# Local layers in one stage each, token mix on scaled weights, and joins folded into the stages ahead of them

## The chip, the cores and the metric

The kernel runs on one core of a Trainium2 chip. The metric is the time of one execution in microseconds (us); all data stand in HBM when it starts, and the output is written back to HBM. The engines are TensorE (PE in the rows; PEld are its weight loads), VectorE (DVE), ScalarE (ACT), GpSimd (POOL) and SyncE (SP), which issues the transfers. Each has its own queue of instructions, worked off in order, and they wait for each other on semaphores.

## The reference

Eight sublayers stand in a chain, each followed by `x = layernorm(x + sublayer(x))`. The change is in the second half of it. In short:

```python
# windowed layers: twice this, x of 4 sequences x 512 tokens x 128 in the kernel's layout
h = shift_token(x)                      # channels 64..127 come from the token before
q, k, v = split(h @ wqkv)               # 8 heads of 64
q, k = rotary_xpos(l2norm(q) * qs, l2norm(k) * ks)
x = x + local_attention(q, k, v) @ wo   # windows of 64 keys and the one before
h = shift_token(x)
h = (h - mean(h)) / sqrt(var(h) + 1e-5) * ln_g + ln_b
a, g = split(h @ w1 + b1)               # 341 hidden channels each
x = x + (a * gelu(g)) @ w2 + b2
# linear attention
out = rmsnorm(attn @ Wout.T + bout, gout)
# token mix
xr = mu_r * x + (1 - mu_r) * x_prev;  xk = mu_k * x + (1 - mu_k) * x_prev
out = sigmoid(xr @ W_r.T) * (square(relu(xk @ W_k.T)) @ W_v.T)
```

Behind them stand the gated delta rule over 8 heads of 128 (`delta_gates`, `delta_rule`) and 32 experts.

## The kernel before, in words

The residual stream stays on the chip: `core.x_tok` holds 16 tiles of 128 tokens with tokens in rows, `core.branch` what a sublayer adds, `core.xn_chan` the operand of the next sublayer with channels in rows. A group is the four tiles of one sequence. All arithmetic is fp32; PSUM has eight banks of 512 columns.

The program is a chain of stages. Each is a block with a program per engine, and the next one starts when all engines are through. A sublayer is one stage, and a stage made by `join` (L108) stands between two of them: it adds the branch, takes mean and variance on VectorE (`bn_stats`, `bn_aggr`), the root on GpSimd, normalises on VectorE, transposes on TensorE and copies to `xn_chan` on ScalarE. The class `Tail` (L396) does the same steps inside a sublayer's stage; full attention and the delta rule use it already.

`windowed_layers` runs, per layer, `local_attention` (L1907), a join with token shift and layer norm (`local_sum`), `gated_gelu` (L2285) and another join (`gelu_sum`, for the last layer `sum3`). In `local_attention` the order of work is written out by hand: `windows` goes over 20 windows, and in window w each engine does stage s of tile w - s, for five stages: projection and rotation, transposes of q and k, scores and softmax, transposes of the shares and products with v, output projection. Each engine has its own list (`window(w)`), in which pieces of different tiles alternate; GpSimd's list is the rotation of k of one tile and the power -0.5 of its norms (`root`), ScalarE's ends a tile with `copy_out` to `branch`. The lines that the rows name: L1992 and L1999 multiply with cosine and sine, L2005 adds, L2012 scales with the norm (on VectorE for q, on GpSimd for k), L2025 is the norm's root, L2225 the norm's sum, L2252 copies transposed shares.

`linear_attention` (L1541) is written out over four batches with lags of one and two (`for at in range(B + 2)`). `token_mix` (L1816) is a hardware loop (`Fori`) of two turns over two batches each: it mixes the token with the one before on VectorE, multiplies with tokens in rows, and squares on VectorE. `delta_rule` (L2498) goes over windows of head and sequence; heads 1 to 6 are a hardware loop, heads 0 and 7 are written out. `Ahead` (L80) loads a stage's weights long before it.

## Time and profile before

| what | value |
|---|---|
| median of 3 runs | 2583.38 us (2582.77 to 2584.91) |
| profiled execution, its own time | 2583.61 us |
| its span, first to last instruction | 2581.8 us |
| TensorE busy | 2345.7 us, 91% of the span |
| VectorE, ScalarE, GpSimd busy | 1705.7, 1379.6, 599.6 us |
| mean granted clock of TensorE | 0.938 |
| layer 0: attention, join, gated GELU, join | 208.9, 20.1, 36.1, 13.5 us |
| layer 1: attention, join, gated GELU, join `sum3` | 210.6, 19.8, 36.0, 21.2 us |
| linear attention, join `sum4` | 67.3, 14.7 us |
| token mix, join `sum5` | 24.7, 14.7 us |
| gates and delta rule | 20.5, 773.8 us |

The stages start at 976, 1255.7, 1543.3, 1625.3 and 1685.2 us of the span (layer 0, layer 1, linear attention, token mix, delta rule). In the rows below, a timeline row reads: start in us, length in us, engine, line, operation, output<-inputs, shapes, number of instructions merged, and in brackets the idle time ahead of it with what ended it. A row of a stretch reads: from:to, length, then busy us with count for PE, PEld, DVE, ACT and POOL, the clock that TensorE was granted as a share of its 2.4 GHz, and the transfers' share and rate.

### The profile page before, as it was taken

How to read it: one execution, taken by the hardware profiler on the slowest of the kernel's cores; microseconds unless marked ns; L12 is line 12 of the kernel's file. 1: busy time of each engine (PE TensorE's matmuls, PEld its weight loads, DVE VectorE, ACT ScalarE, POOL GpSimd, SP SyncE). 2: the span in 40 equal slices, each digit the busy share in tenths (PEclk: the TensorE clock that was granted, in tenths of full speed). 3: DMA queues.
4: the chain of work that ended last, by engine and by line, in shares of the span. 5: the costliest groups of instructions: out<-in, count | busy, mean ns of one | idle time of the engine just before them, and what ended most of it. 6: DMA issues, size and time to landing. Idle time of an engine off the chain costs nothing. (4 is left out here: it accounts for less than half of the span.)

```text
span 2581.8 us, 44841 instructions
## 1 busy us (share of the span) xinstructions
PE 2345.7 (91%) x14697; PEld 1589.2 (62%) x14697; DVE 1705.7 (66%) x3758; ACT 1379.6 (53%) x3649; POOL 599.6 (23%) x557
## 2 busy tenths in 40 slices
PE   7998997999999998997799865479999999999877
PEld 4555664454444444665366534368888888888754
DVE  3666544676766777994599746657777677777634
ACT  5775222777777766884488624234444444444322
POOL 0000001000000007761576412123333232332300
PEclk9999998999999998998799976689999999999969
DMA  4100000000000000000000000001001001001000
GB/s 144 31 1 1 13 20 6 5 5 4 4 4 4 4 0 1 1 2 3 2 2 1 3 1 1 0 35 38 23 17 37 21 17 38 28 10 39 1 1 16
DMA packets 22722, 37.67 MB, mean 15 GB/s; under 512 B 5633, under 2 KB 15905, under 8 KB 20545
## 3 DMA queue, kind: packets, MB, share of 16 engines
q1 hardware_dynamic: 22592, 36.06, 4.2%
q8 instruction: 68, 1.11, 0.2%
q14 instruction: 62, 0.50, 0.1%
HBM read 34.87 MB, written 1.18 MB: 14 GB/s over the span
## 5 line engine op out<-in xcount | busy, mean ns | idle before, releaser
L810 DVE TENSOR_REDUCE full_neg_max<-psum 128x2 f32<-128x1024 f32 x128 | 156.7, 1225 | 96.8 <-PE psum L653 96.8
L2721 PE MATMUL psum<-delta_inverse,delta_defect 128*128 128x128 f32 x1280 | 177.4, 282 | 3.7 <-ACT delta_defect L2848 3.4
L760 ACT ACTIVATE full_probs<-psum,full_neg_max 128x512 f32<-128x512 f32 x256 | 174.6, 692 | 2.1 <-DVE full_neg_max L810 2.1
L2710 PE MATMUL psum<-delta_system,delta_inverse 128*128 128x128 f32 x1280 | 172.8, 278 | 0.9 <-DVE delta_inverse L2991 0.9
L664 PEld LDWEIGHTS psum<-identity,full_probs 128*128 128x128 f32 x1024 | 112.1, 140 | 96.3 <-issue 92.3
L2710 PEld LDWEIGHTS psum<-delta_system,delta_inverse 128*128 128x128 f32 x1280 | 156.4, 191 | 22.2 <-DVE delta_inverse L2991 19.3
L2721 PEld LDWEIGHTS psum<-delta_inverse,delta_defect 128*128 128x128 f32 x1280 | 155.2, 191 | 16.7 <-ACT delta_defect L2848 16.7
L2991 DVE SCALAR_TENSOR_TENSOR delta_inverse<-delta_inverse,psum 128x512 f32<-128x512 f32 x160 | 109.9, 687 | 69.8 <-PE psum L2721 68.9
L653 PE MATMUL psum<-full_k_chan,full_q_chan 64*128 64x512 f32 x512 | 146.0, 648 | 0.9 <-ACT full_v_tok L727 0.7
L2949 DVE SCALAR_TENSOR_TENSOR delta_kq<-psum,rule_w_conv,delta_kq 128x511 f32<-128x511 f32 (+2 forms) x192 | 139.8, 742 | 0.2
L664 PE MATMUL psum<-identity,full_probs 128*128 128x128 f32 x1024 | 138.0, 278 | 1.3 <-ACT full_probs_t L753 1.3
L675 PE MATMUL psum<-full_probs_t,full_v_tok 128*64 128x512 f32 x512 | 137.6, 617 | 1.2 <-DVE full_heads_out_t L796 1.2
L2848 ACT COPY delta_defect<-psum 128x512 f32<-128x512 f32 x160 | 93.8, 586 | 72.5 <-PE psum L2710 72.5
L748 ACT ACTIVATE full_probs<-full_probs,full_inverse 128x512 f32<-128x512 f32 x128 | 92.5, 723 | 74.3 <-DVE full_inverse L783 74.3
L2050 PE MATMUL psum<-window_w_qkv,xn_chan 128*128 128x512 f32 x192 | 120.5, 712 | 11.5 <-PEq L67 3.3
L818 DVE COPY full_probs_t<-psum 128x512 f32<-128x512 f32 x128 | 88.5, 691 | 55.3 <-PE psum L664 55.2
L457 POOL TENSOR_SCALAR full_join_rstd<-full_join_moments 128x4 f32<-128x4 f32 x4 | 0.9, 229 | 524.7 <-DVE full_join_moments L451 524.7
L2855 ACT ACTIVATE delta_u<-psum,beta 128x128 f32<-128x128 f32 x128 | 47.2, 369 | 123.4 <-PE psum L2738 123.4
L2173 ACT ACTIVATE local_probs<-psum,local_neg_max 128x192 f32<-128x192 f32 (+1 forms) x256 | 102.4, 409 | 17.0 <-DVE local_neg_max L2236 16.8
L2664 PE MATMUL psum<-xn_chan,rule_w_in 128*128 128x512 f32 x192 | 101.1, 610 | 10.6 <-POOL delta_corner L2896 6.3
L2025 POOL TENSOR_TENSOR local_norm<-local_norm,local_power 128x16 f32<-128x16 f32 x32 | 93.9, 2935 | 64.3 <-DVE local_norm L2231 63.8
L1302 ACT ACTIVATE experts_gated<-psum 128x512 f32<-128x512 f32 x64 | 38.2, 598 | 122.8 <-PE psum L1264 118.9
(397 smaller groups left out, 5865.7 us busy)
## 6 DMA issues: line engine op xcount, KB each, us to landing
delta_decay<-decay_rows SPq DMA_DIRECT2D x8, 1024.0 KB, 5.3
delta_product<-decay_rows SPq DMA_DIRECT2D x8, 1024.0 KB, 4.6
eight_w<-in_w_experts SPq DMA_DIRECT2D x8, 384.0 KB, 3.0
all_pairs_w_land<-in_w_attn SPq DMA_DIRECT2D x8, 256.0 KB, 2.6
rule_w_in<-in_w_in SPq DMA_DIRECT2D x8, 256.0 KB, 2.5
window_w_qkv<-in_w_qkv_local SPq DMA_DIRECT2D x2, 768.0 KB, 4.4
x_tok<-in_tokens SPq DMA_DIRECT2D x4, 256.0 KB, 3.7
past_weights<-in_w_attn SPq DMA_DIRECT2D x4, 256.0 KB, 4.2
```

The costliest lines, as they stand in the source:

```text
L653: tick = nc.tensor.matmul(banks[:, h, :], q_chan[rows, seq % 2, bass.ts(i, P)], k_chan[rows, seq % 2, :])
L664: tick = nc.tensor.transpose(pt_banks[:, h, bass.ts(j, P)], probs[:, s % P_RING, h, bass.ts(j, P)], core.identity[:])
L675: tick = nc.tensor.matmul(pv_bank[h * E:(h + 1) * E, :], v_tok[:, seq % 4, j, h * E:(h + 1) * E], probs_t[:, seq % 2, h, j, :], start=(j = ...
L760: nc.scalar.activation(probs[:, s % P_RING, h, :], score_banks[s % 2][:, h, :], ACT.Exp, bias=neg_max[:, s % STEPS, h:h + 1], accum_out=ro ...
L810: nc.vector.tensor_reduce(neg_max[:, s % STEPS, :], score_banks[s % 2], AX_X, ALU.max, negate=True).then_inc(max_ready, 1)
L2050: nc.tensor.matmul(free_bank[:], core.xn_chan[:, bass.ts(tile, P)], w_qkv[:, which, :]).then_inc(raw_ready[which], 1)
L2173: tick = nc.scalar.activation(probs[:, s % P_RING, h, W + first:2 * P], both[:, h, first:KEYS], ACT.Exp, bias=neg_max[:, t, head:head + 1] ...
L2664: tick = nc.tensor.matmul(bank[:], w_in[:, which, :], core.xn_chan[:, bass.ts(b, N)])
L2710: tick = nc.tensor.matmul(defect_bank[:, bass.ts(t, P)], x[:, t, :], w[:, t, :])
L2721: tick = nc.tensor.matmul(r_bank[:, bass.ts(t, P)], defect[:, t, :], x[:, t, :])
L2949: nc.vector.scalar_tensor_tensor(out[:, back:N], in_bank[which][:, 0:N - back], w_conv[:, which, TAPS - 1 - back:TAPS - back], out[:, back:N],
L2991: tick = nc.vector.scalar_tensor_tensor(x, x, 2.0, by_tile(r_bank), ALU.mult, ALU.subtract)
```

## The change

Each windowed layer becomes one stage, `windowed_layer`. `add(tile)` on VectorE adds a tile's output to `x_tok` in place of ScalarE's `copy_out`. The layer norm of a group is worked inside the windows four to six windows behind its last tile: `shift_half` (TensorE), `statistics` (VectorE), `root_of_group` (GpSimd), `first_half` (VectorE), `second_half` (ScalarE), `turn_operand` (TensorE), `scale_operand` (ScalarE), and `add_bias` (GpSimd) adds the last bias early, in layer 1 with the kept stream. This holds for groups 0 to 2; group 3 is worked behind the windows between the products of the gated GELU, which are written out (`up(g, c)`: gate and value product of chunk c, `down(g)`: the projection back, 24 matmuls). The last join is folded in: two half copies in layer 0, a `Tail` in layer 1. Linear attention and token mix get a `Tail` too. Token mix scales the weights instead of the tokens (`k_now`, `k_past`, `r_now`, `r_past`), multiplies each with all 512 tokens and the shifted 511, with channels in rows, squares on GpSimd, and transposes the result back. The loop over the delta rule's heads 1 to 6 is written out on TensorE, ScalarE, GpSimd and VectorE; SyncE keeps its loop. The GELU's weights loaded ahead now hold the shift matrices, the norm's gain and offset, and the bias row. The core of the diff:

```diff
+                    nc.vector.tensor_tensor(x, x, projected[:, b % 2, :, :], ALU.add).then_inc(summed, 1)
+                    dve.wait_ge(summed, b + 1)
+                    join_up.statistics(dve, b)
...
+                    if inside(at - 3):
+                        join_up.normalize(dve, at - 3)
...
+                def both_tokens(bank, now, past, g):
+                    nc.tensor.matmul(bank[:], now[:], core.xn_chan[:, bass.ts(g, N)], start=True, stop=False)
+                    return nc.tensor.matmul(bank[:, 1:N], past[:], core.xn_chan[:, g * N:(g + 1) * N - 1],
+                                            start=False, stop=True)
...
+                keys(0)
+                receive(0)
+                keys(1)
+                receive(1)
+                for g in range(B):
+                    values(g)
+                    if g + 2 < B:
+                        keys(g + 2)
+                    to_tokens(g)
+                    if g + 2 < B:
+                        receive(g + 2)
+                    if g > 0:
+                        turn(g - 1)
+                turn(B - 1)
...
+                    nc.gpsimd.tensor_tensor(squared[:, g % 2, :], relued[:, g % 2, :], relued[:, g % 2, :], ALU.mult
+                                            ).then_inc(squared_ready, 1)
...
+                dve.wait_ge(now_ready, 1)
+                nc.vector.tensor_tensor(k_past[:], w_k[:], k_now[:], ALU.subtract).then_inc(past_ready, 1)
+                dve.wait_ge(now_ready, 2)
+                nc.vector.tensor_tensor(r_past[:], w_r[:], r_now[:], ALU.subtract).then_inc(past_ready, 1)
+                mix(0)
+                for g in range(B):
+                    add(g)
+                    if g + 1 < B:
+                        mix(g + 1)
+                    join_up.normalize(dve, g)
...
+        def group_at(w, stage):
+            return [g for g in range(B - 1) if w == GROUP * (g + 1) - 1 + stage]
...
+                def root_of_group(g):
+                    r, minus = rstd[:, group(g)], minus_mean[:, group(g)]
+                    pool.wait_ge(moments_ready, g + 1)
+                    nc.gpsimd.tensor_scalar(r, moments[:, group(g), 1], 1e-5, None, ALU.add).then_inc(var_ready, 1)
+                    pool.wait_ge(var_ready, g + 1)
+                    nc.gpsimd.tensor_tensor(r, r, power[:, 0:T], ALU.pow).then_inc(rstd_ready, 1)
+                    nc.gpsimd.tensor_scalar(minus, moments[:, group(g), 0], -1.0, None, ALU.mult
+                                            ).then_inc(minus_ready, 1)
+                    pool.wait_ge(rstd_ready, g + 1)
+                    pool.wait_ge(minus_ready, 2 * g + 1)
...
+                def add_bias(g):
+                    x = core.x_tok[:, group(g), :]
+                    pool.wait_ge(shifted, g + 1)
+                    pool.wait_ge(first_ready, g + 1)
+                    if g == 0:
+                        pool.wait_ge(gelu_loaded, own_gelu.count["loaded"])
+                    bias = row[:].unsqueeze(1).broadcast_to([P, GROUP, D])
+                    if kept is None:
+                        nc.gpsimd.tensor_tensor(x, x, bias, ALU.add).then_inc(biased, 2)
+                        return
+                    k = kept[:, group(g), :]
+                    nc.gpsimd.tensor_tensor(k, k, bias, ALU.add).then_inc(biased, 1)
+                    pool.wait_ge(biased, 2 * g + 1)
...
+                    for g in group_at(w, 5): add_bias(g)
...
+                    for g in group_at(w, 3): root_of_group(g)
...
+                def shift_half(g):
+                    pe.wait_ge(added, GROUP * (g + 1))
+                    nc.tensor.matmul(shift_bank[:, 0:GROUP * HALF * 2], step[:, 0, :],
+                                     core.x_tok[:, group(g), D // 2:D], start=True, stop=False)
+                    nc.tensor.matmul(shift_bank[:, D // 2:GROUP * HALF * 2], step[:, 1, :],
+                                     core.x_tok[:, g * GROUP:(g + 1) * GROUP - 1, D // 2:D],
+                                     start=False, stop=True).then_inc(shifted, 1)
...
+                def turn_operand(g):
+                    pe.wait_ge(added, min(GROUP * (g + 1) + 1, TILES))
+                    pe.wait_ge(first_ready, g + 1)
+                    pe.wait_ge(second_ready, g + 1)
+                    for t in range(GROUP):
+                        tick = nc.tensor.transpose(out_bank[:, bass.ts(t, P)], operand[:, g * GROUP + t, :],
+                                                   core.identity[:])
+                    tick.then_inc(turned, 1)
...
+                    for g in group_at(w, 4): shift_half(g)
+                    for g in group_at(w, 5): turn_operand(g)
+                    if w == TILES + 2: up(0, 0)
                     for tile in at(w, 1): to_chan(tile, 0)
...
+                def up(g, c):
+                    n, rows = CHUNK * g + c, rows_of(c)
+                    x = core.xn_chan[:, bass.ts(g, N)]
+                    if n == 0:
+                        pe.wait_ge(exp_ready, PAIRS * TILES)
+                    if c == 0:
+                        pe.wait_ge(normed, g + 1)
+                    at_least(pe, gelu_ready, n - 1)
+                    nc.tensor.matmul(gate_banks[n % 2][0:rows, :], w1[:, HID + c * P:HID + c * P + rows], x
+                                     ).then_inc(gate_ready, 1)
+                    at_least(pe, hidden_ready, n - 1)
+                    nc.tensor.matmul(up_banks[n % 2][0:rows, :], w1[:, c * P:c * P + rows], x).then_inc(up_ready, 1)
...
+                up(0, 2)
+                shift_half(B - 1)
+                up(1, 0)
+                down(0)
+                up(1, 1)
+                up(1, 2)
+                turn_operand(B - 1)
+                up(2, 0)
+                down(1)
+                up(2, 1)
+                up(2, 2)
+                up(3, 0)
+                turn_sum(0)
+                down(2)
+                up(3, 1)
+                up(3, 2)
+                turn_sum(1)
+                down(3)
+                turn_sum(2)
+                turn_sum(3)
...
+                def second_half(g):
+                    act.wait_ge(minus_ready, 2 * (g + 1))
+                    for t in range(GROUP):
+                        i = g * GROUP + t
+                        tick = nc.scalar.activation(operand[:, i, D // 2:D], shift_bank[:, t * (D // 2):(t + 1) * (D // 2)],
+                                                    ACT.Identity, bias=minus_mean[:, i:i + 1], scale=rstd[:, i:i + 1])
+                    tick.then_inc(second_ready, 1)
...
+                    nc.scalar.activation(core.xn_chan[:, bass.ts(g, N)], out_bank[:], ACT.Identity,
+                                         bias=column[:, 1, :], scale=column[:, 0, :]).then_inc(normed, 1)
...
-                    for tile in at(w, 4): copy_out(tile)
...
+                    nc.vector.tensor_tensor(x, x, out_bank[:, 0:D], ALU.add).then_inc(added, 1)
...
+                def statistics(g):
+                    dve.wait_ge(added, GROUP * (g + 1))
+                    for i in range(g * GROUP, (g + 1) * GROUP):
+                        nc.vector.bn_stats(parts[:, i, 0, :], core.x_tok[:, i, 0:D // 2])
+                    dve.wait_ge(shifted, g + 1)
+                    for t in range(GROUP):
+                        tick = nc.vector.bn_stats(parts[:, g * GROUP + t, 1, :], shift_bank[:, t * (D // 2):(t + 1) * (D // 2)])
+                    tick.then_inc(parts_ready, 1)
+                    dve.wait_ge(parts_ready, g + 1)
+                    for i in range(g * GROUP, (g + 1) * GROUP):
+                        tick = nc.vector.bn_aggr(moments[:, i, :], parts[:, i, :, :].rearrange("p a c -> p (a c)"))
+                    tick.then_inc(moments_ready, 1)
+                def first_half(g):
+                    dve.wait_ge(moments_ready, g + 1)
+                    dve.wait_ge(rstd_ready, g + 1)
+                    for i in range(g * GROUP, (g + 1) * GROUP):
+                        tick = nc.vector.tensor_scalar(operand[:, i, 0:D // 2], core.x_tok[:, i, 0:D // 2],
+                                                       moments[:, i, 0:1], rstd[:, i:i + 1], ALU.subtract, ALU.mult)
+                    tick.then_inc(first_ready, 1)
...
+                    for tile in at(w, 4): add(tile)
...
+                    for g in group_at(w, 5): first_half(g)
...
+                    for g in group_at(w, 4): statistics(g)
...
-            heads_windows(0, first=True)
-            with engine.Fori(1, H - 1) as head:
-                heads_windows(head)
-            heads_windows(H - 1)
+            for head in range(H):
+                heads_windows(head, first=(head == 0))
...
-        last_bias = windowed_layers(core, full, windowed)
-        join(core, "sum3", branch_bias=last_bias)
+        windowed_layers(core, full, windowed)
         linear_attention(core, "linear", linear)
         linear.give_back()
-        join(core, "sum4")
         token_mix(core, "mix", mix)
         mix.give_back()
-        join(core, "sum5")
```

## Rows read from the trace of the kernel before

**Rows 1.** Busy time by stretch: what follows each layer's attention, and the token mix.
```profile
1184.90:1255.70 70.80, 49.30 (x192) 31.44 (x192) 29.51 (x88) 23.66 (x43) 13.53 (x26) 0.74 0.01 3
...
1465.90:1543.30 77.40, 48.58 (x192) 30.29 (x192) 37.29 (x136) 21.33 (x39) 17.88 (x30) 0.74 0.01 3
...
1625.30:1650.00 24.70, 15.52 (x72) 11.57 (x72) 13.63 (x21) 11.97 (x16) 0.00 (x0) 0.72 0.00 0
```

**Rows 2.** The same view inside the attention's steady windows.
```profile
1050.00:1100.00 50.00, 49.82 (x370) 31.82 (x370) 45.64 (x86) 42.33 (x140) 33.76 (x26) 1.00 0.00 1
```

**Rows 3.** Timeline of one window: start, us, engine, line, operation, count, [idle before <-releaser].
```profile
1060.74 1.20 DVE L2225 TENSOR_REDUCE local_norm<-local_squares 128x16 f32<-128x1024 f32 x1
...
1063.77 2.91 POOL L2025 TENSOR_TENSOR local_norm<-local_norm,local_power 128x16 f32<-128x16 f32 x1 [2.14 <-DVE local_norm L2231]
...
1068.12 1.53 DVE L2012 TENSOR_TENSOR local_q_rotated<-local_part,local_norm 128x512 f32<-128x512 f32 x1
...
1070.12 1.42 POOL L1999 TENSOR_TENSOR local_part<-local_k_raw,window_table 128x256 f32<-128x256 f32 x2 [1.02 <-ACT local_k_raw L2152]
...
1071.49 1.73 POOL L1992 TENSOR_TENSOR local_part<-local_k_raw,window_table 128x512 f32<-128x512 f32 x1
...
1072.35 0.69 DVE L2252 COPY local_probs_t<-psum 128x512 f32<-128x512 f32 x1 [0.26 <-PE psum L2091]
...
1073.27 0.66 PE L2091 MATMUL psum<-identity,local_probs 128*128 128x128 f32 x4
```

**Rows 4.** Timeline: one group's steps in join `local_sum0`.
```profile
1195.46 1.03 POOL L287 TENSOR_TENSOR local_sum_rstd<-local_sum_rstd,local_sum_power 128x4 f32<-128x4 f32 x1
...
1195.85 0.61 DVE L232 BATCH_NORM_STATS2 local_sum_parts<-psum 128x6 f32<-128x64 f32 x4
...
1196.49 0.42 DVE L236 BATCH_NORM_AGGREGATE local_sum_moments<-local_sum_parts 128x2 f32<-128x12 f32 x4
...
1197.20 1.29 ACT L334 ACTIVATE local_sum_operand<-psum,local_sum_minus_mean,local_sum_rstd 128x64 f32<-128x64 f32 x4 [0.78 <-POOL local_sum_minus_mean L309]
```

**Rows 5.** Timeline: TensorE in `gated_gelu` at the full clock.
```profile
1216.53 1.02 PE L2319 MATMUL psum<-xn_chan,gated_w 128*128 x2
...
1217.38 1.02 PE L2323 MATMUL psum<-xn_chan,gated_w 128*128 x2
...
1219.96 5.52 PE L2330 MATMUL psum<-gated_w,gelu_hidden 128*128 128x128 f32 x48
```

**Rows 6.** Timeline: the bias add of join `sum3` and what runs beside it.
```profile
1525.55 2.48 POOL L294 TENSOR_TENSOR branch<-branch,sum_row 128x512 f32<-128x512 f32 x2 [3.28 <-DMA sum_row<-in_b_gelu]
...
1526.85 1.73 DVE L203 TENSOR_TENSOR x_tok<-x_tok,branch 128x512 f32<-128x512 f32 x1 [4.95 <-POOL branch L294]
...
1529.82 0.66 DVE L203 TENSOR_TENSOR x_tok<-x_tok,branch 128x512 f32<-128x512 f32 x1
```

**Rows 7.** Timeline: end of `linear_attention`, and the last groups of join `sum4`.
```profile
1609.25 1.14 DVE L1788 SCALAR_TENSOR_TENSOR branch<-linear_projected,linear_out_rms,lin_g_out 128x128 f32<-128x128 f32 x4 [2.72 <-POOL linear_out_rms L1612]
...
1619.28 0.87 DVE L210 BATCH_NORM_STATS2 sum_parts<-x_tok 128x6 f32<-128x128 f32 x4
...
1620.97 1.03 POOL L287 TENSOR_TENSOR sum_rstd<-sum_rstd,sum_power 128x4 f32<-128x4 f32 x1
...
1622.11 1.11 DVE L221 TENSOR_SCALAR x_tok<-x_tok,sum_moments,sum_rstd 128x128 f32<-128x128 f32 x4 [0.54 <-POOL sum_rstd L287]
...
1623.28 1.12 PE L391 MATMUL psum<-identity,x_tok 128*128 128x128 f32 x4 [0.54 <-DVE x_tok L221]
```

**Rows 8.** Timeline: first key product of `token_mix`.
```profile
1629.24 2.07 PE L1853 MATMUL psum<-mix_x_k,mixing_w_k 128*128 128x512 f32 x2 [4.84 <-DVE mix_x_k L1892]
```

**Rows 9.** Timeline: the scan that opens a window of the delta stage, third sequence of heads 2, 6 and 7.
```profile
1914.91 1.22 DVE L2959 TENSOR_TENSOR_SCAN delta_d_t<-delta_decay,rule_identities 128x512 f32<-128x512 f32 x1
...
2286.33 1.22 DVE L2959 TENSOR_TENSOR_SCAN delta_d_t<-delta_decay,rule_identities 128x512 f32<-128x512 f32 x1
...
2378.91 1.22 DVE L2959 TENSOR_TENSOR_SCAN delta_d_t<-delta_decay,rule_identities 128x512 f32<-128x512 f32 x1
```

More of the change, by code:

```diff
@@ L1618, in _ @@
                         out_root(at - 1)
+                    if inside(at - 2):
+                        join_up.root(pool, at - 2)
             @block.tensor
@@ L1937, in local_attention @@
         probs_t = buf("probs_t", [P, RING, 4, P])
+        w1, w2, b1, step, column, row = (own_gelu.place[n] for n in ("w1", "w2", "b1", "step", "column", "row"))
+        gelu, hidden = buf("gelu", [P, 2, N]), buf("hidden", [P, 2, CHUNK, N])
+        parts, moments = buf("parts", [P, TILES, 2, 6]), buf("moments", [P, TILES, 2])
+        rstd, minus_mean = buf("rstd", [P, TILES]), buf("minus_mean", [P, TILES])
+        operand = core.branch
         heads_out_t = buf("heads_out_t", [P, PAIRS, P])
@@ L2035, in window @@
                         scale(pool, nc.gpsimd, tile, 1)
+                    for g in group_at(w, 3): root_of_group(g)
                 windows(window)
+                root_of_group(B - 1)
+                add_bias(B - 1)
+                if join_up:
+                    join_up.prepare(pool)
+                    for g in range(B):
+                        join_up.root(pool, g)
             @block.tensor
@@ L2210, in _ @@
                 windows(window)
+                for c in range(CHUNK):
+                    gate(0, c)
+                second_half(B - 1)
+                for c in range(CHUNK):
+                    gate(1, c)
+                scale_operand(B - 1)
+                for c in range(CHUNK):
+                    gate(2, c)
+                gate(3, 0)
+                evacuate_sum(0)
+                gate(3, 1)
+                gate(3, 2)
+                for g in range(1, B):
+                    evacuate_sum(g)
             @block.vector
@@ new lines, in _ @@
+                gated(0, 0)
+                statistics(B - 1)
+                gated(0, 1)
+                gated(0, 2)
+                first_half(B - 1)
+                for g in range(B):
+                    if g + 1 < B:
+                        gated(g + 1, 0)
+                    add_up(g)
+                    if g + 1 < B:
+                        gated(g + 1, 1)
+                        gated(g + 1, 2)
+                    if join_up:
+                        join_up.normalize(dve, g)
@@ L2579, in by_half_tile, with windows @@
             return bank[:, 0:T * HALF].rearrange("p (t c) -> p t c", t=T)
-        def windows(engine, window):
+        def windows(window):
             def heads_windows(head, first=False):
@@ L2811, in _ @@
                 pe.wait_ge(constants_ready, 2)
-                windows(pe, window)
+                windows(window)
                 pe.wait_ge(k_decayed_ready, H * B)
@@ L2888, in _ @@
                 act.wait_ge(constants_ready, 2)
-                windows(act, window)
+                windows(window)
                 for g in range(B):
```

371 lines of the change are left out of this document (212 added, 159 removed).

## The prediction

> **What bounds the kernel now.** I read the page first. Its line of TensorE's clock stands at 9 in most of 40 slices and falls between slices 22 and 26, which is where the edited code runs. Then I cut the span into stretches by stage with the busy-time view. The local layers' attention is bound by TensorE: in its steady windows TensorE is busy 49.82 of 50 us, VectorE 45.64, ScalarE 42.33, GpSimd 33.76, at clock 1.00 [rows 2]. What follows it is not bound by any engine. After layer 0's attention 70.8 us pass with 49.3 of TensorE busy at clock 0.74, after layer 1's 77.4 us with 48.6 [rows 1]; the idle parts are the two joins of each layer, where one group's statistics, root, operand and transpose follow one another. Last I read the order of one window [rows 3], because the change puts new work into it.
>
> **Windowed layers, after the attention.** Count from the end of the last output product of tile 15. On TensorE at the full clock a pair of passes over 512 columns takes 0.85 us (1217.38 less 1216.53), so one `up(g, c)`, two products, takes 1.7; 48 products of the down projection take 5.52, so one `down(g)` 2.76 [rows 5]. A shift is 256 and 192 columns, 0.75 by the 512-column price; four transposes are 0.66 [rows 3]. In order: `up(0,2)` to 1.7, the shift to 2.5, the gate half of `up(1,0)`, then its other half waits for `gated(0,1)`, which VectorE reaches only after the statistics of the last group (0.60 + 0.61 + 0.42 [rows 4]), at about 4.4; so 1.1 us of stall, and `up(1,0)` ends at 5.3, `down(0)` at 8.1, `up(1,1)` and `up(1,2)` at 11.5, the turn of the last operand at 12.2, `up(2,0)` 13.9, `down(1)` 16.7, three ups 21.8, the first transpose of a sum 22.5, `down(2)` 25.3, two ups 28.7, a transpose 29.4, and a wait until 29.6 for the last hidden chunk, `down(3)` 32.4. The last group's root (1.03 and three short steps, 1.8 in all) and second half (1.29 [rows 4]) end near 7.0, long before the turn at 11.5: that work hides under products. Behind `down(3)` stand an add (0.7), the transposes (0.66) and two half copies (1.2), with hand-overs: 35.7 for layer 0 against 70.8, a gain of 35.1. Layer 1 has a norm there: statistics 0.87 + 0.38, root 0.23 + 1.03, normalise 1.11, transposes, copy [rows 7]: 39.5 against 77.4, a gain of 37.9. The products keep TensorE busy without a long gap, so I take the full clock; if it ran these products at the lower level their 28 us would double, and I see nothing that would do that.
>
> **Windowed layers, inside the windows.** This is where part of it is given back, three times per layer (groups 0 to 2). By work alone a group costs TensorE 0.75 + 0.66 = 1.4 us, and the windows have no idle TensorE to hide it; VectorE gets 16 small adds for 16 copies taken from ScalarE, and per group 1.65 of statistics and 0.95 of first half. But GpSimd's queue is in the way. `root_of_group(g)` stands ahead of the next tile's key rotation and waits for `statistics(g)`, which VectorE reaches after that window's `norm_sums`. Read on [rows 3], in which 1060.74 is the norm sum that opens the stretch: statistics would end at 1060.74 + 1.20 + 1.65 = 1063.6, the root of the group at 1065.4, then two sine products 1.42, the cosine 1.73 (the rows at 1070.12 and 1071.49 are the next tile's), and the tile's own norm root 2.91. That root would run from 1068.6 to 1071.5 where it now runs from 1063.77 to 1066.68: 4.9 late. VectorE's scaling of q now starts at 1068.12 and would start at 1071.6, 3.5 late; with an add of 0.25 and the first half of 0.95 its copy of the last transposes (1072.35) comes 4.7 late, and TensorE's transpose at 1073.27 waits for that copy. ScalarE's second half waits for the same root and holds the copies of v and q by about 3, in the same time. So 4.7 per group, TensorE's own 1.4 inside it. The bound below is 1.4 (the wait is absorbed by the slack of the windows, VectorE's 4.4 in 50 us); above, 8 (the 4.9 of GpSimd and the 3.1 of second half and group root come one after another). I take 4.7, which is read from the order in which the queues meet. The first two ups inside window 18 add 3.4 us of products, of which its gaps take up about 1.1: 2.3. Together 3 x 4.7 + 2.3 = 16.4, with rounding 16.5 per layer, 33 for both; bounds 2 x 6.5 and 2 x 26.3.
>
> The bias moves onto GpSimd beside VectorE. In the join VectorE's add of 128x512 from two SBUF inputs took 1.73 us while GpSimd's bias add ran, and 0.66 after it [rows 6]. An add of the bias in a window may so cost VectorE up to 1.07; nine such adds are 9.6 us at most, and I take 0, since VectorE's products that meet it there already run at lengths that hold such meetings (1.53 for the scaling of q [rows 3]). The Trainium skill, page "SBUF — State Buffer", section "Who interferes with whom", has this as a rule: a VectorE instruction with two SBUF inputs contends with a GpSimd instruction that reads SBUF. By that rule the change moves a contention from joins into windows, and up to 9.6 us would come on top of the sum; the trace agrees with the rule, 1.73 against 0.66.
>
> **Linear attention.** Today stage and join take 82.0 us (1543.3 to 1625.3). The last batch ends at 1609.25 + 1.14 = 1610.4 [rows 7]. The join's steps now come three batches early, but VectorE and GpSimd do them in order: normalize(0) delays the third division by about 1.6, two turns stand before the last output projection, together 2.2; and `root` of batch 2 stands behind `out_root` of batch 3 on GpSimd, so normalize(2) holds `finish(3)` by another 2.5. The last batch then ends at 1615.1, and add and statistics 2.1, root 1.6, normalise 1.1, transposes 1.2 and copy 0.8 end it at 1622: a gain of 3.3 (bounds 0 and 8, the latter with neither delay).
>
> **Token mix.** Today 24.7 [rows 1] and its join 14.7, 39.4 together. The change removes five VectorE passes per batch of mixing, squares on GpSimd, and loads ScalarE's function table once, where four loads stand now. It doubles the products of keys and receptance: 3.4 per batch for 1.7, 0.85 for values, 0.66 for each of two transpose sets, 5.6 per batch. The first key product of today's stage lasted 2.07 for its two passes [rows 8] where such a pair lasts 1.02 at the full clock [rows 5]; so I give the first key products 3.4, the rest the full clock. By the queues: first values end at 10.4, the fourth at 24.6, the last add at 28.4, statistics, root, normalise, turn and copy at 34.3. A gain of 5; bounds 12 (all hidden but the tail) and -7 (lower clock throughout).
>
> **Delta stage.** Its six loop heads are written out. The same sequence starts at 1914.91 in head 2, at 2286.33 in head 6 and 2378.91 in head 7, which is written out already [rows 9]: 92.9 per head in the loop and 92.6 across its end. So 0, at most 6 x 0.3 = 1.8. One more us I give for layer 1's attention starting on a clock that has not fallen.
>
> **The sum.** The execution took 2583.6 us, span 2581.8 and 1.8 around it, 0.2 over the median. 2583.6 - 35.1 - 37.9 + 33 - 3.3 - 5 - 1 = 2534.3; against the median, 2534.
>
> **Rivals.** (a) The windows absorb the group work: only 1.4 per group. For it speaks idle GpSimd of 2.14 before each root; against it that this idle is shorter than 4.9. 2534 - 20 = 2514. (b) The waits add up, 8 per group, from the busy shares of VectorE and ScalarE: 2534 + 20 = 2554. (c) The token mix is bound by doubled products on the lower clock: 12 more, 2546; against it that its products follow each other. (d) Slower than before: GpSimd's root in the windows costs each of six groups more than 4.7 + 49.3/6 = 12.9 us, a whole window of 12.2; it would take a wait that each time misses a full turn of the pipeline, say 14 per group, 2590. The queue order shows one late tile, and GpSimd, 33.8 busy of 50, catches up in the next window. (e) No change that can be told: the same at 12.9, 2583. (f) The written-out heads save a stall at each jump: with the 0.3 per head by which heads in the loop are longer, 1.8 in all, 2532 [rows 9]. The Trainium skill, page "Runtime: NRT & Kernel Launch", section "Instruction fetch mechanics", says that a taken branch breaks sequential prefetch and stalls until the target page is fetched; by that rule the six jumps would each give a stall back. The trace agrees at most to 0.3 us a jump.
>
> **Chances and range.** Forecast 0.50; (a) 0.19, (b) 0.18, (c) 0.05, (d) 0.03, (e) 0.01, (f) 0.04. The range 2511 to 2560 reaches to (a) and (b) with the bounds of linear attention and token mix on either side, and leaves out some 2 in 10. Differences under 0.2%, 5 us, can't be told from no change here. Faster 0.96, within 0.2% 0.01, slower 0.03.
>
> **What would show it.** After the last output product of each layer, about 36 and 39.5 us to the next stage at clock 1.00; three windows per layer longer by 4 to 5 us than their neighbours, with GpSimd idle until the group's moments and then a late norm root, and VectorE idle before L2012's successor; VectorE's last normalise of the linear stage some 11 us after the last output projection; one table load in the token mix and its products at full clock; heads of the delta stage still 92.6 to 92.9 us. If the long windows are missing, (a) holds; if they are 8 or more, (b); if the clock falls inside the products after the attention, the gain there was mis-sized.

## The result and the profile after

The kernel after takes 2570.02 us (median of 5 runs, 2565.14 to 2571.51), the kernel before beside it 2584.91 (5 runs, 2582.77 to 2588.02): a ratio of 0.994, 95% interval 0.9926 to 0.9947. The forecast was 2534 with a range of 2511 to 2560. The direction was right; the size was 15 us in place of 50, and the time lies outside the range.

First the busy time by stretch of the kernel after, one row each for layer 0's windows, what follows them, the same two for layer 1, linear attention and token mix (columns as in [rows 1]):

```profile
975.90:1218.70 242.80, 213.48 (x1441) 134.10 (x1442) 183.18 (x388) 165.01 (x514) 145.10 (x113) 0.91 0.00 1
...
1218.70:1254.10 35.40, 31.84 (x161) 20.17 (x159) 14.39 (x37) 13.44 (x23) 3.01 (x6) 1.00 0.00 1
...
1254.10:1497.10 243.00, 214.91 (x1441) 134.40 (x1442) 182.78 (x388) 166.31 (x515) 148.68 (x116) 0.92 0.00 1
...
1497.10:1536.30 39.20, 32.22 (x160) 20.43 (x158) 23.04 (x81) 11.15 (x19) 9.37 (x16) 0.95 0.00 1
...
1536.30:1613.30 77.00, 45.23 (x176) 33.29 (x176) 51.13 (x136) 30.98 (x141) 19.50 (x28) 0.68 0.00 1
...
1613.30:1647.00 33.70, 24.31 (x72) 11.80 (x73) 15.16 (x58) 9.02 (x16) 9.26 (x13) 0.85 0.00 0
```

Compare rows 2 and 4 with the first two of [rows 1]: 35.4 us where 70.8 stood, 39.2 where 77.4 stood, at clock 1.00 and 0.95. Linear attention with its join takes 77.0 (82.0 before), token mix 33.7 with its join (39.4). All of that is 84 us gone. But the windows, 208.6 and 210.1 us before, now take 242.8 and 243.0: 67 us are given back where 33 were expected. (A layer's sum is good to some 2 us: its third norm sum came between 9.8 and 12.2 us behind the second in the traces of all kernels, those with the windowed layers unchanged included.) In the profiled execution (2565.14 us, the lowest of the five) the sum by stage, against 2583.6 before, is layer 0 -1.2, layer 1 -5.4, linear attention -5.0, token mix -5.7, and about 1 in stages that the diff leaves alone or only unrolls.

So the question is one row of the windows. VectorE sums the squares of each tile's norms once per window, so the distance between two such sums is a window's length. In layer 0 of the kernel before they stood at 1060.74 and 1072.96, 12.22 apart. After:

```profile
1049.11 1.21 DVE L2510 TENSOR_REDUCE local_norm<-local_squares 128x16 f32<-128x1024 f32 x1
...
1061.10 1.21 DVE L2510 TENSOR_REDUCE local_norm<-local_squares 128x16 f32<-128x1024 f32 x1
...
1082.75 1.21 DVE L2510 TENSOR_REDUCE local_norm<-local_squares 128x16 f32<-128x1024 f32 x1
```

The window that holds a group's work takes 21.65 us, 9.43 more; the one ahead of it 11.99 for 11.13, 0.86 more. Together 10.3 per group. (Three of the four measured group windows take 21.65 us, the first of layer 1 takes 20.99. A layer's third group has no later norm sum to measure against; its rows below are of the same kind.) In the windows behind them the lengths of before come back: 11.76 us to the hundredth, 12.39 to 0.3 us. The timeline of the third group, TensorE and what it waits for:

```profile
1180.06 1.03 POOL L2145 TENSOR_TENSOR local_rstd<-local_rstd,local_power 128x4 f32<-128x4 f32 x1
...
1184.92 2.91 POOL L2137 TENSOR_TENSOR local_norm<-local_norm,local_power 128x16 f32<-128x16 f32 x1
...
1186.43 0.66 PE L2251 MATMUL psum<-local_probs_t,local_v_tok 128*64 128x128 f32 x8
...
1187.92 1.69 DVE L2124 TENSOR_TENSOR local_q_rotated<-local_part,local_norm 128x512 f32<-128x512 f32 x1 [3.32 <-POOL local_norm L2137]
...
1189.54 0.27 DVE L2542 TENSOR_TENSOR x_tok<-x_tok,psum 128x128 f32<-128x128 f32 x1
...
1189.81 0.67 DVE L2537 COPY local_probs_t<-psum 128x512 f32<-128x512 f32 x1
...
1190.40 0.54 DVE L2521 TENSOR_REDUCE local_neg_max<-psum 128x2 f32<-128x384 f32 x1
...
1190.86 0.97 DVE L2561 TENSOR_SCALAR branch<-x_tok,local_moments,local_rstd 128x64 f32<-128x64 f32 x4
...
1191.93 1.09 PE L2284 MATMUL psum<-identity,branch 128*128 128x128 f32 x4 [4.84 <-issue]
...
1192.81 1.06 PE L2210 MATMUL psum<-identity,local_q_rotated 128*128 128x128 f32 x4
...
1195.06 1.11 PE L2239 MATMUL psum<-identity,local_probs 128*128 128x128 f32 x4
...
1198.69 0.66 PE L2251 MATMUL psum<-local_probs_t,local_v_tok 128*64 128x128 f32 x8
```

Read it from the top. GpSimd works the group's root at 1180.06 and is late with the tile's norm root (1184.92); VectorE's scaling of q waits 3.32 us for that. So far it is the prediction's chain. Then comes what it did not have: TensorE stops after the product at 1186.43 and stands still for 4.84 us before L2284, `turn_operand`. That is the transpose of the normed operand. It stands in TensorE's list ahead of the transposes of q, and it needs VectorE's `first_half` (L2561, 1190.86), which stands behind the late scaling of q, an add, a copy and a maximum. And after the gap TensorE is slow: sets of four transposes take 1.09, 1.06 and 1.11 us against 0.66 in [rows 3]. Rows of two views show the clock, at the first group's gap and behind it:

```profile
1072.00:1074.00 2.00, 1.16 (x13) 0.75 (x11) 1.94 (x2) 1.80 (x4) 1.92 (x2) 1.00 0.01 4
...
1074.00:1076.00 2.00, 0.00 (x0) 0.00 (x0) 2.00 (x5) 0.00 (x0) 0.65 (x1) 0.84 0.00 0
...
1076.00:1078.00 2.00, 0.14 (x1) 0.17 (x2) 1.75 (x6) 0.00 (x0) 0.01 (x1) 0.50 0.00 0
...
1080.00:1082.00 2.00, 2.00 (x10) 1.52 (x10) 0.00 (x0) 1.11 (x3) 1.85 (x2) 0.50 0.00 0
...
1082.00:1084.00 2.00, 2.00 (x21) 1.49 (x21) 1.86 (x3) 1.32 (x6) 0.00 (x0) 0.95 0.00 0
```

TensorE idles from 1073.2 to 1077.9, the granted clock falls from 1.00 to 0.50, its lower level of 1.2 GHz, and comes back after some 6 us. VectorE loses time to GpSimd's late keys too: at the first group its sine product of 128x256 lasted 1.26 us (at 1073.68) beside GpSimd's scaling of k, where one such product takes 0.41 alone.

### The profile page after: what moved, and what is told of

The parts are those of the page before. It is cut to its first block and busy times, and to the rows that moved or that the text cites. A ratio compares the mean times of both kernels' runs of the same rounds, so it can differ in the third digit from the quotient of the medians.

```text
span 2563.4 us, 43253 instructions
## 1 busy us (share of the span) xinstructions
PE 2341.9 (91%) x14681; PEld 1587.6 (62%) x14681; DVE 1678.4 (65%) x3763; ACT 1362.0 (53%) x3610; POOL 604.8 (24%) x558
## 5 line engine op out<-in xcount | busy, mean ns | idle before, releaser
L2537 DVE COPY local_probs_t<-psum 128x512 f32<-128x512 f32 (+1 forms) x128 | 78.6, 614 | 48.4 <-PE psum L2239 47.0
```

## The experiments

The first theory: TensorE's place for `turn_operand` costs the wait (about 4.8 us a group), and the clock's fall the rest. The rival: GpSimd's root in the wrong place causes all of it, and TensorE's wait is only where it shows. A second pair of kernels asks the same of the unrolled heads and of the joins.

**The group's root moved.** In GpSimd's window `root_of_group` goes from the end, where it waits 6.83 us for the next window's statistics and holds the next keys, to a place behind them:

```diff
                         turn_cos(pool, nc.gpsimd, tile, 1)
+                        for g in group_at(w, 4): root_of_group(g)
                         root(tile)
...
-                    for g in group_at(w, 3): root_of_group(g)
```

> Changed kernel, with GpSimd's root_of_group moved one window on, between the cosine product and the norm root of the next tile. Theory A (GpSimd's order makes the tile's norm root late, and TensorE's turn of the operand waits behind VectorE's scaling of q): the norm root starts about 3.2 us earlier, TensorE's idle before the turn falls from 4.8 to about 1.6 us and its clock stays up, so a group costs the windows 4 to 5 us in place of 10.3, and the kernel ends 30 to 38 us earlier, 2532 to 2540. Rival B (the added work of VectorE alone stretches the window): the group still costs about 10, time 2570. Rival C (the early place of the turn in TensorE's list is all that counts): falls by no more than 1 to 2 us per group, 2558 to 2564.

Measured: 2549.07 us, ratio 0.987 (0.9844 to 0.9894). Layer 0's windows take 234.6 us, layer 1's 234.2; a group's window 18.15 to 19.68. TensorE's idle ahead of the turn falls from 4.7 to 2.2 us but does not go, and the clock still falls. The time lies between what theory A (2532 to 2540) and rival C (2558 to 2564) expected, so neither holds alone; rival B (2570) falls.

**The turn last.** In TensorE's window `turn_operand` goes from ahead of the transposes of q to the end:

```diff
-                    for g in group_at(w, 5): turn_operand(g)
                     if w == TILES + 2: up(0, 0)
...
                     for tile in at(w, 3): product(tile, 3)
+                    for g in group_at(w, 5): turn_operand(g)
```

> Changed kernel, with TensorE's turn_operand moved to the end of its window, GpSimd's order unchanged. Theory A: the transposes of q no longer wait for first_half, but still for the late norm root; idle falls from 4.8 to about 2.5 us per group, the clock may stay up, a group costs 6 to 8 in place of 10.3, time 2545 to 2555. Rival B: no change, 2570. Rival C (the place of the turn is all): a group costs 1.5 to 3, time 2515 to 2525.

Measured: 2545.76 us, ratio 0.986 (0.9828 to 0.9885). The group's window is 17.2 (1061.75 to 1078.94 between norm sums), no idle time stands ahead of the turn, and the granted clock stays at 1.00 from 1050 to 1104. One moved line, and 24 us, at the near end of theory A's 2545 to 2555. Yet GpSimd's root is where it was, and VectorE still waits for it, 1.9 us at the first group and 3.3 at the third: the two causes are separate, and each of the two moves gives part. At layer 0's second group the clock did fall, to a mean of 0.76 from 1119 to 1126, and that window took 17.18 us, as long as the first: VectorE's wait for the root was 1.1 us there in place of 1.9, so the fall went into a wait that was there.

**The heads in a loop again.** The delta rule's heads 1 to 6 in a hardware loop on all engines, as before; nothing else.

```diff
-            for head in range(H):
-                heads_windows(head, first=(head == 0))
+            heads_windows(0, first=True)
+            with engine.Fori(1, H - 1) as head:
+                heads_windows(head)
+            heads_windows(H - 1)
```

> Changed kernel, with the delta rule's heads 1 to 6 in a hardware loop again. Theory: the delta stage takes 773.6 to 775.6 us, the time stays within 2 us of the changed kernel's, 2568 to 2572. Rival (written-out heads cost fetches): 3 us or more faster than the changed kernel. Rival (they save jumps): 2 us or more slower.

Measured: 2566.61 us over 7 runs, ratio 0.995 (0.9929 to 0.9963), which includes that of the kernel after. From the first scan of the stage to the last, 711.9 us in the loop (this kernel and before) and 711.7 written out. Unrolling is worth 0.2 us for the six turns of the loop.

**Both moves.**

> The kernel after with both moves at once: the turn of the normed operand last in TensorE's window, and GpSimd's roots of the group between its turned keys and the root of the norms. With the turn alone moved the window that holds a group's work took 17.2 us (12.2 without a group's work), and the scaling of q still stood 1.9 to 3.3 us behind the root of the norms. If that wait is what keeps the window at 17.2, the second move takes about 1.5 us more out of each of the six groups: group window about 15.7, kernel about 2537. Rival: the window is then filled by VectorE's own work (about 12.2 + 4.7 = 16.9 us), so the second move gives at most 0.3 us a group and the time stays within 2 us of 2546.

Measured: 2529.5 us, ratio 0.979 (0.9773 to 0.9812); the windows take 226.9 and 224.5 us. The first branch holds, with more than it said: a group's window is 14.7 us in three of the four that norm sums measure, so VectorE's own work does not fill 16.9; it fits into waits that were there. By the medians the two moves gave 21 and 24 us alone and give 40.5 together. The second group of layer 0 took 17.49, and its rows are worth a look. These are two pieces of TensorE at the first group and the same two at the second, each with the gap ahead of it, and the clock of the second:

```profile
1066.03 0.63 PE L2239 MATMUL psum<-identity,local_probs 128*128 128x128 f32 x4 [0.74 <-DVE local_probs_t L2537]
...
1068.85 1.12 PE L2198 MATMUL psum<-window_w_qkv,xn_chan 128*128 128x512 f32 x2 [1.51 <-ACT local_v_tok L2395]
...
1117.14 0.63 PE L2239 MATMUL psum<-identity,local_probs 128*128 128x128 f32 x4 [0.74 <-DVE local_probs_t L2537]
...
1119.97 2.07 PE L2198 MATMUL psum<-window_w_qkv,xn_chan 128*128 128x512 f32 x2 [1.50 <-ACT local_v_tok L2395]
...
1112.00:1119.00 7.00, 5.72 (x40) 3.36 (x40) 6.18 (x24) 5.00 (x17) 3.90 (x6) 1.00 0.01 4
...
1119.00:1126.50 7.50, 6.53 (x25) 4.16 (x26) 3.23 (x8) 4.33 (x15) 4.26 (x3) 0.54 0.00 1
```

The gaps are the same, 0.74 and 1.5 us, but behind the first the product lasts 1.12 us and behind the second 2.07, at clock 0.54 over the next 7.5 us. Here the same two gaps left the clock alone in one group, and in another it fell and the window took 2.8 us more. The clock also fell at the third group of both layers, where gaps of 0.74 and 1.12 us stand (its mean is 0.93 and 0.91 over the 20 to 25 us there).

**And the norm's floor ahead of the statistics.** On VectorE `norm_floor` moves from behind `take_heads` to just behind `norm_sums`, ahead of the group's statistics.

> As the one before, and the floor under the squared norms ahead of the group's statistics on VectorE, so that GpSimd's root of the norms (2.9 us) starts about 1.7 us sooner in the group's window. If the root of the norms is still what q waits for, 1 to 1.7 us a group go, six groups: 6 to 10 us below the kernel with both moves. If the window is filled by VectorE's own work, nothing goes.

Measured: 2534.22 us (2529.34 to 2538.37, the trace from near the upper end), ratio 0.980 (0.9776 to 0.9819): no gain that can be told. One group window is 14.86 and the one ahead of each group fell from 12.0 to 11.62, but the other three are 16.52 to 17.73. TensorE now meets gaps of 0.95 and 1.47 us in quick succession at each of the four, and at these three the clock falls behind them, here to 0.53:

```profile
1066.65 0.63 PE L2239 MATMUL psum<-identity,local_probs 128*128 128x128 f32 x4 [0.95 <-DVE local_probs_t L2537]
...
1069.44 2.08 PE L2198 MATMUL psum<-window_w_qkv,xn_chan 128*128 128x512 f32 x2 [1.47 <-ACT local_v_tok L2395]
...
1062.00:1069.40 7.40, 5.01 (x36) 2.88 (x34) 7.05 (x24) 5.23 (x19) 4.46 (x6) 0.96 0.01 2
...
1069.40:1076.00 6.60, 6.56 (x25) 4.23 (x26) 2.30 (x6) 3.40 (x12) 3.33 (x3) 0.53 0.00 1
```

The second gap ends with `local_v_tok`: ScalarE's copy of v stands behind the second half of the operand, which waits for the group's root.

**The copy of v first.** On top of the last kernel, ScalarE copies v ahead of the second half:

```diff
                     for tile in at(w, 3): exponent(tile, 3)
+                    for tile in at(w, 1): copy_raw(tile, 2)
                     for g in group_at(w, 5): second_half(g)
                     for g in group_at(w, 6): scale_operand(g)
-                    for tile in at(w, 1): copy_raw(tile, 2)
```

> As the kernel with both moves and the floor first, and on ScalarE the copy of v ahead of the second half of the normed operand, so that TensorE no longer waits 1.47 us for it before the query product. Theory: the windows of 16.5 and 17.7 us in the kernel with the floor first come from TensorE's clock (granted 0.50 in 1070 to 1074 after idle 0.95 and 1.47), so without the second idle the clock stays at 1.00 and all six are at 14.9 or below, up to 9 us less: about 2526. Rival: the copy's wait is only moved (q's copy comes later), windows unchanged, 2534.

Measured: 2522.32 us (2520.84 to 2524.63), ratio 0.976 (0.974 to 0.9772). The same stretches:

```profile
1065.93 0.63 PE L2239 MATMUL psum<-identity,local_probs 128*128 128x128 f32 x4 [0.94 <-DVE local_probs_t L2537]
...
1067.18 1.13 PE L2198 MATMUL psum<-window_w_qkv,xn_chan 128*128 128x512 f32 x2
...
1062.00:1069.40 7.40, 6.41 (x42) 3.70 (x40) 6.73 (x24) 5.92 (x22) 4.47 (x6) 1.00 0.01 2
...
1069.40:1076.00 6.60, 6.33 (x55) 4.09 (x53) 5.80 (x13) 5.91 (x17) 2.69 (x3) 1.00 0.01 1
```

The second gap is gone, the clock stays at 1.00, in all six groups, and the four windows that norm sums measure take 14.54 to 14.55 us. This is the fastest kernel of the study, 48 us below the kernel after, by four moved lines and no other change. Layer 0's windows take 221.4 us, 12.8 over the kernel before, for all the work that was moved into them.

**The clock alone.** The kernel after, with nothing moved, and work for TensorE in its gap that nobody uses:

```diff
                     for g in group_at(w, 5):
+                        pe.wait_ge(raw_copied[1], min(w + 1, TILES))
+                        for _ in range(16):
+                            nc.tensor.matmul(free_bank[:, 0:P], core.identity[:], core.identity[:])
                         turn_operand(g)
```

> The kernel after, with nothing moved, and 16 extra 128-column products into a free bank ahead of the turn of the normed operand, in TensorE's idle 4.8 us (about 2.6 us of work at full clock); they compute nothing that is used. Theory: of the 9.4 us by which the group's window is longer, the wait itself is about 4.8 us and the rest is TensorE at half clock afterwards (granted 0.50 in 1076 to 1082). If so the clock stays at 1.00 behind the filler and the window falls from 21.65 to about 18.5 us, 6 groups x 3 = 18 us less, about 2552. Rival: the clock's fall costs nothing because other engines set the end; then the window stays at 21.6 and the kernel at 2570.

Measured: 2557.45 us, ratio 0.990 (0.9882 to 0.9915): 13 us faster than the kernel after by adding 96 useless products. The timeline of TensorE, and the clock over 11 us, this kernel's row and then that of the kernel after:

```profile
1073.48 3.84 PE L2351 MATMUL psum<-identity 128*128 128x128 f32 x32
...
1078.24 0.63 PE L2284 MATMUL psum<-identity,branch 128*128 128x128 f32 x4 [0.92 <-issue]
...
1078.70 0.60 PE L2210 MATMUL psum<-identity,local_q_rotated 128*128 128x128 f32 x4
...
1072.00:1083.00 11.00, 10.08 (x89) 8.22 (x88) 8.07 (x15) 5.03 (x14) 6.85 (x7) 1.00 0.00 1
```

```profile
1072.00:1083.00 11.00, 6.30 (x43) 4.94 (x41) 6.56 (x13) 3.40 (x8) 6.44 (x6) 0.69 0.00 1
```

The turn starts at 1078.24, no earlier than the 1077.9 before, but the transposes behind it take 0.63 and 0.60 us, not 1.09 and 1.06. The group's window is 19.75 to 20.24 us; the two longer ones, 20.08 and 20.24, are those in which the clock had fallen ahead of the extra products, at two shorter gaps (a mean of 0.72 over 1122 to 1128 and over 1340 to 1346). By the layers' windows (236.3 and 238.3 for 242.8 and 243.0) the clock's own share is 1.9 us a group, 11.2 in all, by the medians 12.6: less than the 3 a group expected, since only part of the chain behind the gap runs on TensorE. The rival that it costs nothing falls.

**The joins alone.** The kernel before with linear attention and token mix of the kernel after; the windowed layers and the delta rule as before.

> The kernel before with linear attention and token mix of the kernel after, joins inside; the windowed layers stay as before. The two stretches shortened by 5.0 us and 5.8 us in the trace of after, so 2584.9 - 10.8 = 2574. Rival: part of that was the windowed layers' doing (what they leave ready at their end); then the gain is under 9 us.

Measured: 2574.74 us, ratio 0.995 (0.9935 to 0.9972), 9.9 us gained beside 10.8 in the trace of the kernel after. So by the medians (the interval is 5 us to either side) two thirds of the change's gain come from its smaller part.

**Without the floor's move.** The kernel with both moves and the copy of v first.

> The kernel with both moves (five of six group windows 14.7 us, one 17.5 us with the clock at 0.50) and the copy of v ahead of the second half. The idle of 1.51 us before the query product goes: 1.0 to 1.5 us in each of six groups and the 2.8 us of the one slow window: 2518 to 2522. Rival: the q chain on VectorE, which waits for the q copy on ScalarE, sets the window; nothing goes but the clock's share, 2527 to 2530.

Measured: 2527.38 us, ratio 0.978 (0.9763 to 0.9796). The four group windows are 14.35 to 14.37, with the clock at 1.00 in all six groups. That is 2 us below the kernel with both moves and 5 above the fastest, and the intervals overlap with either. By the windows the floor's move is worth 0.2 us a group: with it the group's window and the one ahead take 14.55 and 11.62, without it 14.37 and 12.00. The rest of the 5 us is not shown to come from the move. (The expectation counted six windows; norm sums measure four, and the clock had fallen at three groups, not one.) The copy of v takes 0.3 us out of a clean group window, not 1.0 to 1.5; what it mostly does is to keep the clock.

**The bias at the end of GpSimd's window.** `add_bias` stands first in GpSimd's window, waits for `first_half` (3.3 us at the first group in the kernel after, 3.8 to 3.9 at a layer's first two groups in the last kernel) and holds the next keys. Here it is moved behind `scale`, on top of the last kernel:

> As the one before, and GpSimd adds the bias at the end of its window, behind the keys of the next tile, which stood 4.26 us behind it in the trace with both moves. If the keys' turn is on the path, 1 to 2 us a group go (6 to 10 us in all); if the keys have slack there (their scaled result was needed about 8 us later), nothing goes within 2 us.

Measured: 2530.19 us, ratio 0.978 (0.9768 to 0.98). The times do not tell it from the last kernel, but the windows do: they are 15.34 us where they were 14.37. VectorE's products of q with the tables, first without the move, then with it, and GpSimd's beside the latter:

```profile
1068.96 0.41 DVE L2111 TENSOR_TENSOR local_part<-local_q_raw,window_table 128x256 f32<-128x256 f32 x1
...
1070.62 0.68 DVE L2104 TENSOR_TENSOR local_part<-local_q_raw,window_table 128x512 f32<-128x512 f32 x1
```

```profile
1072.68 1.67 POOL L2111 TENSOR_TENSOR local_part<-local_k_raw,window_table 128x256 f32<-128x256 f32 x2 [0.34 <-ACT local_k_raw L2395]
...
1072.81 0.95 DVE L2111 TENSOR_TENSOR local_part<-local_q_raw,window_table 128x256 f32<-128x256 f32 x1
...
1074.31 1.27 POOL L2104 TENSOR_TENSOR local_part<-local_k_raw,window_table 128x512 f32<-128x512 f32 x1
...
1075.02 1.12 DVE L2104 TENSOR_TENSOR local_part<-local_q_raw,window_table 128x512 f32<-128x512 f32 x1
```

0.41 became 0.95 and 0.68 became 1.12, 0.98 together, the window's 0.97. GpSimd's keys, no longer held, now run beside VectorE's queries, and both read two inputs from SBUF. The waiting bias had kept them apart. Neither branch of the expectation holds.

**The statistics spread.** On top of it, each tile's `bn_stats` of the unshifted half in its own window, behind `add`.

> As the one before, and the statistics of each tile's unshifted half in the tile's own window (0.2 us on VectorE in each) in place of four in the group's window (0.6 us in a row). If VectorE's row of work sets the group window, 0.6 us a group go and up to 0.2 us come in each other window: -3.6 + 6 = about +2 at the worst, -3.6 at the best. A small change either way.

Measured: 2534.77 us, ratio 0.981 (0.9795 to 0.9827), 4.6 us above the kernel that it builds on where +2 was the bound; the intervals overlap by 0.0005, and the windows tell more. Group windows fall by 0.5 to 14.85, but neighbours grow by 1.1 (11.76 to 12.83, 11.67 to 12.73). Two rows each show why, the cosine products of k on GpSimd and of q on VectorE, without and with the spreading:

```profile
1048.81 0.71 DVE L2104 TENSOR_TENSOR local_part<-local_q_raw,window_table 128x512 f32<-128x512 f32 x1
...
1048.93 1.72 POOL L2104 TENSOR_TENSOR local_part<-local_k_raw,window_table 128x512 f32<-128x512 f32 x1
```

```profile
1048.96 1.28 POOL L2104 TENSOR_TENSOR local_part<-local_k_raw,window_table 128x512 f32<-128x512 f32 x1
...
1049.02 1.76 DVE L2104 TENSOR_TENSOR local_part<-local_q_raw,window_table 128x512 f32<-128x512 f32 x1
```

The new instruction lasts 0.23 us and pushes the product of q by 0.21. Without it VectorE starts 0.12 us before GpSimd and takes 0.71 us while GpSimd takes 1.72; with it GpSimd starts 0.06 us earlier and takes 1.28, and VectorE takes 1.76. Who comes second pays.

## Why the prediction was wrong, step by step

- **After the attention, 35.7 and 39.5 us:** measured 35.4 and 39.2. The products ran at the full clock as taken (layer 1's mean of 0.95 comes from the tail behind the last of them), and the steps came where they were put: in layer 0 `down(0)` ended 8.5 us behind the last output product for 8.1, the last turn 12.4 for 12.2, `down(3)` 32.3 for 32.4.
- **Inside the windows, 4.7 us a group:** this step failed. Measured 10.3 a group, 34.2 and 32.9 us a layer in place of 16.5. The chain through GpSimd came as written (at the third group its norm root ended at 1187.83, 6.0 behind the group's root), and VectorE's scaling of q waited for it, at the first group until 10.96 us behind the norm sum where 10.9 was worked out. But the working took TensorE's new transposes as 0.66 us of work and looked for the one stall at an old instruction, the transpose of the shares. It did not ask what `turn_operand` itself waits for, nor what is queued behind it: in each list the new instruction is a barrier for all behind it. By the prediction's own sign, 8 or more a group, rival (b) comes nearer, but its price of 8 was too low as well, because it added queue delays only. The first two experiments' moves take most of it away, and with four lines moved a group costs 2.8 us in its two windows (14.55 and 11.62 against 12.22 and 11.13) and 0.3 to 0.7 in the one behind (12.67 to 13.12 against 12.39), under the forecast's 4.7.
- **The clock in the windows, taken as 1.00:** missed. The prediction looked for a fall only behind the attention. The fillers put its price at 1.9 us a group, 11 to 13 us of the kernel.
- **One more us for layer 1's attention, which starts on a clock that has not fallen:** its first product took 1.10 us for 2.04, but its first norm sum came only 0.3 us sooner behind the stage's start (5.9 for 6.2). The rest of that us is not seen.
- **The bias adds, taken as 0 of at most 9.6:** in the kernel after no cost shows. At the first group the add ran from 1077.98 to 1079.25, when VectorE had ended `first_half` at 1077.75 and stood idle until 1082.14. The reason is one the prediction did not see: `add_bias` waits for VectorE and is itself the fence. Moved, it cost 0.97 a group. The rule cited from the Trainium skill, page "SBUF — State Buffer", section "Who interferes with whom", is borne out by these rows (0.95 against 0.41, 1.76 against 0.71); the page adds that issue order decides who blocks, and the last two pairs agree: 0.71 beside 1.72 where VectorE came first, 1.76 beside 1.28 where GpSimd did.
- **Linear attention -3.3, token mix -5:** measured -5.0 and -5.7 in the kernel after, within their bounds. In the token mix the steps came where they were put: the first values ended at 10.8 us for 10.4, the fourth at 24.0 for 24.6. Linear attention is the same in twelve traces and took 76.7 to 80.0 us in them (79.5 in the kernel with the joins alone), a gain of 2 to 5.3, so its 5.0 says little against the 3.3.
- **Delta stage 0:** measured 0.2 us from first scan to last. (From its first instruction to the next stage's, the whole stage took 779.6 us before, 781.4 after and 781.3 with the loop again; the difference lies ahead of the first scan and behind the last, and the loop has no part in it.) Rival (f) falls; the page "Runtime: NRT & Kernel Launch" of the Trainium skill, section "Instruction fetch mechanics", has a stall at a taken branch whose target lies outside the pages in hand, and at these six turns none beyond 0.03 us each is seen.
- **Rival (a), the windows absorb it:** not in the kernel as changed. With four lines moved the kernel reaches 2522, between (a)'s 2514 and the forecast.

The terms add up: of the 31 us by which the profiled execution missed 2534.3, the windows carry 34, and linear attention and token mix give 2.5 back.

## What to carry to other kernels

When work is put into a hand-ordered window, write down for every new instruction what it waits for and what stands behind it in its own queue, on each engine; the work itself was 1.4 us of TensorE a group here, and its place cost 7.5 (10.3 in the kernel after, 2.8 with four lines moved). Put an instruction that waits for another engine's late result at the end of the list, and where a gap on TensorE can't be avoided, count the time behind it at the lower clock. Before two engines' elementwise work is freed from a wait, look whether the wait kept them from reading SBUF at the same time.

## What the runs showed of the hardware

- TensorE's clock fell inside a dense stage in a single gap of 4.7 us, to 0.50 for some 6 us, and after two gaps of 0.95 and 1.47 us with 1.3 us of work between them in three of four groups of one trace. Two gaps of 0.74 and 1.50 us left it at 1.00 in three groups of another trace and not in a fourth. What tells these apart stays open.
- Work that nobody uses, 3.84 us of it in each gap, made the kernel 13 us faster: the transposes behind the gap ran at 0.63 and 0.60 us in place of 1.09 and 1.06.
- A VectorE product of 128x512 from two SBUF inputs took 0.68, 0.71, 1.12 or 1.76 us by when it met one of GpSimd; a shift of 0.21 us decided over 1.05.
- A fall of the clock need not cost anything: 17.18 us for a window in which it fell, 17.19 for one in which it stayed at 1.00, where VectorE waited for GpSimd in both (1.1 and 1.9 us).
